# Two query tiles by two key tiles in the blocks of a feed-forward attention

## The diff under test

A unit of work is now two query tiles by one head pair, eight groups of two key tiles; a score matmul has 256 columns instead of 128, four in a group instead of eight. An accumulator holds the two heads of a pair for both tiles, so both tiles are finished together, after 16 groups. The rings of z and of turned z have four slots, outputs are emitted behind group 22, 30, ... instead of 18, 26, ..., and `add_output` follows two fixups later instead of one. At the end of a stage the last two outputs come after the last attend; the last norms of the next sequence come ahead of the last two additions.

```diff
+FFN_UNITS = [(two, hp) for two in range(NT // 2) for hp in range(2)]
+UNIT_GROUPS = NT // 2
+FFN_OUT_LAG = 22
...
 for _n in range(0, FFN_GROUPS, 2):
     FFN_RING += [("scores", _m) for _m in (_n + 3, _n + 4) if _m < FFN_GROUPS]
-    if _n % 8 == 2 and _n > 16:
-        FFN_RING.append(("out", _n // 8 - 2))
+    if _n % 8 == FFN_OUT_LAG % 8 and _n >= FFN_OUT_LAG:
+        FFN_RING.append(("out", (_n - FFN_OUT_LAG) // 8))
...
     def scores(n):
-        for j, hi in itertools.product(range(GROUP), range(2)):
-            hp, qt, kt = blocks[j]
-            i = t.matmul(pw[:, hi * 512 + j * 128:hi * 512 + (j + 1) * 128],
-                         k.ksel[hi * 64:(hi + 1) * 64, hp * S + kt * 128:hp * S + (kt + 1) * 128],
-                         k.qsel[hi * 64:(hi + 1) * 64, hp * S + qt * 128:hp * S + (qt + 1) * 128],
+        for j, hi in itertools.product(range(2), range(2)):
+            i = t.matmul(pw[:, hi * 512 + j * 256:hi * 512 + (j + 1) * 256],
+                         k.ksel[hi * 64:(hi + 1) * 64, hp * S + (kt0 + j) * 128:hp * S + (kt0 + j + 1) * 128],
+                         k.qsel[hi * 64:(hi + 1) * 64, hp * S + two * 256:hp * S + (two + 1) * 256],
...
     def attend(n):
+        u, kt0 = n // UNIT_GROUPS, 2 * (n % UNIT_GROUPS)
+        hp, m = FFN_UNITS[u][1], 16 * f + u
+        if kt0 == 0 and m >= 2:
+            t.wait_ge(k.ff, m - 1)
+        for j, side, hi in itertools.product(range(2), range(2), range(2)):
+            kt, h = kt0 + j, 2 * hp + hi
+            c0 = hi * 512 + j * 256 + side * 128
+            i = t.matmul(k.pb[u % 2][:, (2 * side + hi) * 65:(2 * side + hi + 1) * 65], pt[:, c0:c0 + 128],
+                         k.vstrips[:, h * 1040 + kt * 65:h * 1040 + (kt + 1) * 65],
+                         start=(kt == 0 and side == 0 and hi == 0), stop=(kt == NT - 1 and side == 1 and hi == 1))
+        if kt == NT - 1:
+            i.then_inc(k.fa, 1)
...
-        if n % 8 == 2 and n > 16:
-            pe_ffn_out(t, k, f, n // 8 - 2)
+        if n % 8 == FFN_OUT_LAG % 8 and n >= FFN_OUT_LAG:
+            pe_ffn_out(t, k, f, (n - FFN_OUT_LAG) // 8)
     attend(FFN_GROUPS - 1)
-    pe_ffn_out(t, k, f, NT - 2)
...
     for i in range(NT):
         fixup(i)
-        if i >= 1:
-            add_output(i - 1)
-        if ci == 0 and i >= 1:
-            norm_after(i - 1)
+        if i >= 2:
+            add_output(i - 2)
+        if ci == 0 and i >= 2:
+            norm_after(i - 2)
...
     if ci and b + 1 < NB:
         norm_next_batch(NT - 2)
-    add_output(NT - 1)
-    if ci == 0:
-        norm_after(NT - 1)
-    elif b + 1 < NB:
         norm_next_batch(NT - 1)
+    for i in (NT - 2, NT - 1):
+        add_output(i)
+        if ci == 0:
+            norm_after(i)
...
 def turn_z(q, k, f, i):
-    if i >= 3:
-        q.wait_ge(k.fo, 16 * f + i - 2)
-    q.dma_start_transpose(k.zt_ring[i % 3].rearrange("p (c t) -> p c t", c=2), k.z_ring[i % 3])._wait_ge(
-        k.ff, 16 * f + i + 1).then_inc(k.d_zf[i % 3], 16)
+    if i >= 4:
+        q.wait_ge(k.fo, 16 * f + i - 3)
+    q.dma_start_transpose(k.zt_ring[i % 4].rearrange("p (c t) -> p c t", c=2), k.z_ring[i % 4])._wait_ge(
+        k.ff, 16 * f + 2 * (i // 2) + 2).then_inc(k.d_zf[i % 4], 16)
```

More of the change, by code:

```diff
@@ L165, in __init__ @@
         self.wsel = self.wselg[:, 0:6144]
-        self.z_ring = [self.zstrip[:, i * 256:(i + 1) * 256] for i in range(3)]
-        self.zt_ring = [self.zstrip[:, 768 + i * 256:1024 + i * 256] for i in range(3)]
+        self.z_ring = [self.zstrip[:, i * 256:(i + 1) * 256] for i in range(4)]
+        self.z_pairs = [self.zstrip[:, i * 512:(i + 1) * 512] for i in range(2)]
+        self.zt_ring = [self.zstrip[:, 1024 + i * 256:1280 + i * 256] for i in range(4)]
         self.qsel = self.qk_strm[:, 0:4096]
@@ L204, in __init__ @@
         self.d_sel = [a(f"d_sel{i}") for i in range(6)]
-        self.d_zf = [a(f"d_zf{i}") for i in range(3)]
+        self.d_zf = [a(f"d_zf{i}") for i in range(4)]
         self.d_wo = a("d_wo")
@@ L272 @@
 GROUP = 4
-FFN_BLOCKS = [(hp, qt, kt) for qt in range(NT) for hp in range(2) for kt in range(NT)]
-FFN_GROUPS = len(FFN_BLOCKS) // GROUP
+FFN_UNITS = [(two, hp) for two in range(NT // 2) for hp in range(2)]
+UNIT_GROUPS = NT // 2
+FFN_GROUPS = len(FFN_UNITS) * UNIT_GROUPS
+FFN_OUT_LAG = 22
 QT_PAIRS = [(7, 8)] + [(15 - i, i) for i in range(7)]
@@ L385, in z_uses @@
 def z_uses(f, i):
-    return (6, 5, 5)[i % 3] * f + i // 3 + 1
+    return 4 * f + i // 4 + 1
 def core_buffer(k, kind, n):
@@ L450, in pe_router @@
         for half in range(2):
-            i = t.matmul(k.pb[6 + half][0:16, 0:512], k.ones16, k.acc[R % 2][:, half * 512:(half + 1) * 512],
+            i = t.matmul(k.pb[half][0:16, 0:512], k.ones16, k.acc[R % 2][:, half * 512:(half + 1) * 512],
                          start=True, stop=True)
@@ L545, in pe_ffn_out @@
     ffn_released(t, k, f, FFN_AT["out", i])
-    t.wait_ge(k.d_zf[i % 3], 16 * z_uses(f, i))
+    t.wait_ge(k.d_zf[i % 4], 16 * z_uses(f, i))
     ob = ffn_buffer(k, "out", i)
@@ L550, in pe_ffn_out @@
         for ch in range(2):
-            m = t.matmul(ob[:, cols], k.zt_ring[i % 3][:, ch * 128:(ch + 1) * 128],
+            m = t.matmul(ob[:, cols], k.zt_ring[i % 4][:, ch * 128:(ch + 1) * 128],
                          k.wo[:, ch * 1024 + half * 512:ch * 1024 + (half + 1) * 512], start=(ch == 0), stop=(ch == 1))
@@ L559, in scores @@
     def scores(n):
-        blocks = group_blocks(FFN_BLOCKS, n)
+        (two, hp), kt0 = FFN_UNITS[n // UNIT_GROUPS], 2 * (n % UNIT_GROUPS)
         pw = ffn_buffer(k, "scores", n)
         ffn_released(t, k, f, FFN_AT["scores", n])
-        for j, hi in itertools.product(range(GROUP), range(2)):
-            hp, qt, kt = blocks[j]
-            i = t.matmul(pw[:, hi * 512 + j * 128:hi * 512 + (j + 1) * 128],
-                         k.ksel[hi * 64:(hi + 1) * 64, hp * S + kt * 128:hp * S + (kt + 1) * 128],
-                         k.qsel[hi * 64:(hi + 1) * 64, hp * S + qt * 128:hp * S + (qt + 1) * 128],
+        for j, hi in itertools.product(range(2), range(2)):
+            i = t.matmul(pw[:, hi * 512 + j * 256:hi * 512 + (j + 1) * 256],
+                         k.ksel[hi * 64:(hi + 1) * 64, hp * S + (kt0 + j) * 128:hp * S + (kt0 + j + 1) * 128],
+                         k.qsel[hi * 64:(hi + 1) * 64, hp * S + two * 256:hp * S + (two + 1) * 256],
                          start=True, stop=True, tile_position=(hi * 64, 0))
@@ L606, in pe_ffn @@
     if ci:
+        pe_ffn_out(t, k, f, NT - 2)
         pe_ffn_out(t, k, f, NT - 1)
@@ L632, in pe_attn_qkv @@
         elif u == 1:
+            pe_ffn_out(t, k, f, NT - 2)
             pe_ffn_out(t, k, f, NT - 1)
-            t.wait_ge(k.fe, FFN_GROUPS * (f + 1))
+            t.wait_ge(k.fr, 16 * f + 14)
         elif u == 2:
@@ L828, in act_ffn_attn @@
     groups = LN_GROUPS[L] if L < 3 * NB else []
-    first = 8 * 1 + 4 if ci else 8 * 3 + 2
+    first = 8 * 2 + 2 if ci else 8 * 4
     log_at = {8 * (hi - 1) + first: (lo, hi) for lo, hi in groups if hi < NT and (ci or hi - lo == 2)}
@@ L1015, in dve_router @@
         v.wait_ge(r["gb"], R)
-    mean = k.pwide[0 if R % 2 else 3]
+    mean = k.pwide[0 if R else 3]
     if R % 2:
@@ L1090, in fixup @@
         v.reciprocal(rd[:, 0:4], ob[:, :, 64:65])._wait_ge(k.fa, m + 1).then_inc(*c.on(k.dve))
[L1091 to L1096, removed]
+        two, hp = FFN_UNITS[i]
+        v.tensor_tensor(rd[:, 4:8].rearrange("p (t h) -> p t h", t=2), rd[:, 0:4].rearrange("p (t h) -> p t h", t=2),
+                        k.gate_row[:, None, 2 * hp:2 * hp + 2].broadcast_to([128, 2, 2]), ALU.mult)._wait_ge(
+                            *c.at).then_inc(*c.on(k.dve))
+        gated = c.at
+        if hp == 0 and z_uses(f, 2 * two) > 1:
+            for tt in (2 * two, 2 * two + 1):
+                v.wait_ge(k.d_zf[tt % 4], 16 * (z_uses(f, tt) - 1))
+        out = k.z_pairs[two % 2].rearrange("p (t e) -> p t e", t=2)[:, :, hp * 128:(hp + 1) * 128]
+        v.tensor_tensor(out.rearrange("p t (h d) -> p t h d", d=64), ob[:, :, 0:64].rearrange("p (t h) d -> p t h d", t=2),
+                        rd[:, 4:8].rearrange("p (t h) -> p t h", t=2)[:, :, :, None].broadcast_to([128, 2, 2, 64]),
+                        ALU.mult)._wait_ge(*gated).then_inc(*c.on(k.ff))
     def add_output(i):
@@ L1145, in dve_ffn_attn @@
                 norm_next_batch(i - 2)
-            for j in ([0, 1] if i == 0 else [i + 1]):
-                if j < NT:
-                    stats_next_batch(j)
+            for j in ([0, 1], [2], [3], [])[i] if i < 4 else [i]:
+                stats_next_batch(j)
     if ci and b + 1 < NB:
         norm_next_batch(NT - 2)
-    add_output(NT - 1)
-    if ci == 0:
-        norm_after(NT - 1)
-    elif b + 1 < NB:
         norm_next_batch(NT - 1)
+    for i in (NT - 2, NT - 1):
+        add_output(i)
+        if ci == 0:
+            norm_after(i)
 def dve_ffn(v, k, c, b, ci):
@@ L1423, in pool_ffn @@
             if i % 2 == 0 and i:
```

(29 more changed lines are left out.)

## What the kernel has to compute

```python
def ffn(x):                                   # x: B, 2048 (S), 1024
    dist = softmax(mean(x @ Wr + br, axis=1)) # the router, one choice for a sequence
    top_vals, top_idx = top_k(dist, 4)
    g = gates of the four heads
    Qk, Kk, Vk = (proj(W, b)[top_idx] * g for W, b in (q, k, v))
    scores = einsum('bksd,bktd->bkst', Qk, Kk) / sqrt(64)
    out = einsum('bkst,bktd->bksd', softmax(scores), Vk)
    return out.reshape(B, S, 256) @ Wo + bo

x = x + 0.5 * ffn(layernorm(x))
x = x + differential_attention(layernorm(x))
x = x + 0.5 * ffn(layernorm(x))
```

## Baseline

| | |
|---|---|
| median of 3 runs | 1810.29 us (1808.55 to 1815.7) |
| the profiled execution, its time | 1804.22 us |
| its span | 1802.7 us |
| TensorE matmul busy | 1560.1 us (87%) |
| TensorE weight load busy | 1047.0 us (58%) |
| ScalarE busy | 1229.1 us (68%) |
| VectorE busy | 1173.3 us (65%) |
| chain that ended last, by engine | TensorE 56%, ScalarE 27%, DMA 6%, issue 4%, VectorE 4% |
| the exponentials of the four stages (L834) | 256 of 1136 ns and 172 of 1107 ns, besides a smaller group |
| their scores (L565) | 4096 matmuls, 64x128 |

### Its profile

One profiled execution on the slowest core, in us unless ns is written; L12 is line 12 of the kernel. 1 busy time (PEld: TensorE's weight loads), 2 busy tenths in 40 slices (PEclk: granted clock), 3 DMA queues, 4 the chain that ended last, 5 costly groups with the idle time before them and its releaser, 6 DMA issues.

```text
span 1802.7 us, 51984 instructions; the slowest of 8 cores (1788.7 to 1802.7 us)
## 1 busy us (share of the span) xinstructions
PE 1560.1 (87%) x21068; PEld 1047.0 (58%) x21068; DVE 1173.3 (65%) x2613; ACT 1229.1 (68%) x1532; POOL 476.9 (26%) x624
## 2 busy tenths in 40 slices
PE   5787789997899998788859877999889999979786
PEld 0265544445777887365535655444477888846554
DVE  6556778785567777465666377888756777766122
ACT  1159955557899996149931998555598899821996
POOL 2201100003347777201112010000133677651000
PEclk9899999998999999899979999999999999989998
DMA  9714832338122221415754365333551332141122
GB/s 225 114 32 85 134 69 80 88 82 190 30 45 43 49 44 33 77 49 141 179 136 86 66 123 98 77 85 86 152 93 32 49 50 43 32 71 25 44 81 91
DMA packets 264924, 148.95 MB, mean 83 GB/s; under 512 B 230308, under 2 KB 236468, under 8 KB 264696
## 3 DMA queue, kind: packets, MB, share of 16 engines
q1 hardware_dynamic: 230502, 71.61, 20.7%
q0 software_dynamic: 33088, 73.74, 17.3%
q10 hardware_dynamic: 1106, 0.28, 0.1%
HBM read 78.67 MB, written 33.62 MB: 62 GB/s over the span
## 4 chain that ended last, share of the span: by engine, by line
PE 56%; ACT 27%; DMA 6%; issue 4%; DVE 4%; POOL 2%; POOLq 0%; DVEq 0%
PE ps L619 18%; ACT reg_a L834 13%; PE ps L711 13%; PE ps L688 7%; ACT scr L834 6%; PE ps L667 5%; PE ps L510 3%; PE ps L526 3%; ACT pt L834 3%; PE ps L513 3%; ACT scr L912 3%; DMA big_b<-qk_strm 2%; ACT qk_strm L912 1%; PE ps L551 1%; DMA zstrip<-zstrip 1%
## 5 line engine op out<-in xcount | busy, mean ns | idle before, releaser
L912 ACT ACTIVATE scr<-ps 128x1024 bf16<-128x1024 f32 x364 | 354.6, 1033 | 51.7 <-PE ps L688 51.2
L565 PE MATMUL ps<-qk_strm 64*128 64x128 bf16 x4096 | 196.1, 220 | 84.7 <-ACT reg_a L834 39.0
L711 PE MATMUL ps<-big_b,scr 128*128 128x129 bf16 x2912 | 228.3, 224 | 17.8 <-DVE zstrip L1235 8.2
L834 ACT ACTIVATE reg_a<-ps 128x1024 bf16<-128x1024 f32 x256 | 237.1, 1136 | 3.3 <-PE ps L565 3.3
L619 PE MATMUL ps<-big_b,reg_a 128*128 128x512 bf16 x1024 | 226.6, 379 | 3.2 <-DVE zstrip L1094 3.2
L565 PEld LDWEIGHTS ps<-qk_strm 64*128 64x128 bf16 x4096 | 124.2, 95 | 149.8 <-issue 138.9
L711 PEld LDWEIGHTS ps<-big_b,scr 128*128 128x128 bf16 x2912 | 178.7, 99 | 43.7 <-issue 25.2
L912 ACT ACTIVATE qk_strm<-ps 128x1024 bf16<-128x1024 f32 x180 | 180.2, 1036 | 17.7 <-PE ps L688 17.3
L619 PEld LDWEIGHTS ps<-big_b,reg_a 128*128 128x128 bf16 x1024 | 100.0, 98 | 124.5 <-issue 4.1
L834 ACT ACTIVATE scr<-ps 128x1024 bf16<-128x1024 f32 x172 | 168.4, 1107 | 5.7 <-PE ps L565 5.7
L1476 POOL TENSOR_TENSOR scr<-scr,tri_bf 128x256 bf16<-128x256 bf16 x172 | 116.5, 681 | 173.2 <-ACT scr L912 173.0
(11 more groups left out here) (171 smaller groups left out, 2727.8 us busy)
## 6 DMA issues: line engine op xcount, KB each, us to landing
x_res<-x POOLq DMA_DIRECT2D x32, 512.0 KB, 8.0
y<-x_res POOLq DMA_DIRECT2D x32, 512.0 KB, 3.8
vhat_d<-vprod SPq DMA_DIRECT2D x32, 258.0 KB, 2.9
zstrip<-attn_wvT POOLq DMA_DIRECT2D x16, 512.0 KB, 4.0
qhat_d<-zstrip SPq DMA_DIRECT2D x32, 256.0 KB, 2.4
big_b<-vhat_d POOLq DMA_DIRECT2D x4, 1032.0 KB, 8.4
big_b<-attn_wqT POOLq DMA_DIRECT2D x16, 256.0 KB, 5.5
big_b<-attn_wkT POOLq DMA_DIRECT2D x16, 256.0 KB, 5.1
```

Source lines behind the costliest of these rows:

```text
L565: i = t.matmul(pw[:, hi * 512 + j * 128:hi * 512 + (j + 1) * 128], k.ksel[hi * 64:(hi + 1) * 64, hp * S + kt * 128:hp * S + (kt + 1) * 128 ...
L711: i = t.matmul(k.pb[m % 2][:, hi * 129:(hi + 1) * 129], k.p_core[n % 6][:, c0:c0 + 128], k.values(kt)[:, p * 129:(p + 1) * 129], start=(kt ...
L834: s.activation(out=k.p_ffn[ci][n % 6], in_=ffn_buffer(k, "scores", n), func=AF.Exp, scale=0.125)._wait_ge(k.fs, FFN_GROUPS * f + n + 1).th ...
L912: s.activation(out=k.p_core[n % 6], in_=core_buffer(k, "scores", n), func=AF.Exp, scale=0.125)._wait_ge(k.cs, CORE_GROUPS * b + n + 1).the ...
```

## Measured

Change in run time: +4.4%.

The changed kernel took 1894.92 us, the median of 4 runs, beside 1812.99 us for the kernel before; the ratio is 1.0445, with a 95% interval of 1.0405 to 1.0484.

A forecast was written before the change was run, and what follows sets the result against it. ScalarE's exponentials were taken to set the pace, delayed by late additions in the shared buffer ring: 87 - 8 - 6 + 2 = 75 us, less some 5 us of overlapping waits, on 1812.99 us gave 1880 us, range 1850 to 1902.

The forecast's parts named there:

- the ring of three: Feed-forward attention stages: scores and outputs share three PSUM buffers, so scores N+7 wait for the addition of an output to x.
- TensorE has slack: Four feed-forward attention stages: ScalarE sets the pace, so halving score matmuls and their weight loads buys nothing directly.
- A chain of 3.4 us: Attention stages: exponential N+4's end through scores, eight attends, fixup, addition and next scores, 3.4 us against ScalarE's 1.83 us in hand.
- The forecast's wait of 1.55 us: Attention stages: ScalarE idles about 1.55 us for each output, waiting for scores.
- Fourteen outputs that make ScalarE wait in each stage: Each of four attention stages: 14 outputs each idle ScalarE about 1.55 us, 56 waits in all.
- the 87 forecast: Four attention stages: 56 waits of 1.55 us each add 87 us.
- The ends of the stages: Last tiles' additions and norms leave the last fixup's path: 4 us back twice, 6 at the middle router, 2 lost at the kernel's end.
- 4 each at the ends of the first and the third stage: Stage ends: the fixup that releases the projections no longer follows the last tiles' additions and norms, 4 us back, twice.
- 6 ahead of the middle router: Behind the second stage: norms for the middle router's means now precede the last additions, 6 us back.
- 2 lost at the end of the kernel: Kernel end: the last two outputs come together, 2 us lost.
- Old waits hidden by the new ones: First stages: some 5 us of existing waits overlap the new ones and come off the loss.
- The other side that the forecast named: Attention stages: TensorE runs further ahead, additions come in time, only the tails remain: 1793 us; faster was given 0.06.

## Looking back

### Why the prediction was right

The forecast was 1880 us, between 1850 and 1902, and 0.91 for slower; the kernel took 1894.92 us.

**The main cause.** VectorE's program puts the addition of an output behind a fixup whose accumulator is finished only after the output. Until that addition is done, scores have no free buffer in the ring of three, so TensorE waits 1.91 us and ScalarE, which sets the pace, about 1.6 us at each of 13 outputs in each of four stages. With the addition put ahead of the fixup, and nothing else, the time fell from 1892.2 to 1800.97 us (both with plain copies for the transposing DMAs); the kernel before with the same copies took 1801.76 us. With the old blocks of one query tile by four key tiles put back and the late addition kept, it stayed at 1883.76 us, again with copies. So the order of two VectorE steps is the whole loss, and the block is worth nothing that these runs show.

**TensorE has slack, so fewer score matmuls buy nothing: right.** 4096 score matmuls of 128 columns became 2048 of 256. With the additions in time, the 127 exponentials of a stage that stand in one piece took 116.53 us, as before 0.92 us each.

**A chain of 3.4 us, from one exponential through the fixup and the addition to the next scores, against the two exponentials of 1.83 us that ScalarE has in hand: right.** From the end of an exponential (1778.90) to the next that had to wait (1782.37) the changed kernel took 3.47 us: 0.14 of handover, scores 0.40, attends 0.36, the fixup with its handovers 0.86, the addition 1.14, and 0.57 for handover and the scores. The forecast's wait of 1.55 us measured 1.64 there, and 20.3 us at the 13 outputs of the fourth stage, 1.56 each. A unit of eight exponentials became 1.75 us longer, for from start to end a broken row of eight takes more than the 7.34 us of an unbroken one, here 7.44. The Trainium skill (TensorE: Matmul & The Clock Gate, "Architectural detail: the array is 16× 32×32, not 1× 128×128") calls VectorE's queue a strict FIFO. The trace agrees: the output was ready at 1778.33 and VectorE idle, yet the addition began at 1780.58, behind the fixup.

**Fourteen outputs that make ScalarE wait in each stage: one too many.** The fourteenth is emitted behind group 126, and no scores are left to want its buffer. 52 waits at 1.75 us are 91 us instead of the 87 forecast.

**The ends of the stages: the terms were mis-sized, and on balance nothing came back.** The forecast took 12 us off: 4 each at the ends of the first and the third stage and 6 ahead of the middle router, less 2 lost at the end of the kernel. The scores that it took for the last of a stage were not: a further group followed at 915.37 us in the second stage before and at 1118.93 in the third, so the ends looked longer than they were. The last exponentials of the first and the third stage (start us, us), before and then after:

```profile
240.24 2.02 ACT L834 ACTIVATE scr<-ps 128x1024 bf16<-128x1024 f32 x2
...
1118.38 2.10 ACT L834 ACTIVATE scr<-ps 128x1024 bf16<-128x1024 f32 x2
```

```profile
259.70 1.94 ACT L837 ACTIVATE scr<-ps 128x1024 bf16<-128x1024 f32 x2
...
1173.61 1.94 ACT L837 ACTIVATE scr<-ps 128x1024 bf16<-128x1024 f32 x2
```

The third stage's projections began 3.1 us behind them before (1123.55) and 1.75 us now (1177.30), the first stage's 3.1 us before (245.33) and 3.1 us now (264.70): 1.3 us back instead of 8. The middle router's means came 15.2 us behind the last exponential before and 11.5 us now: 3.7 back instead of 6. At the end of the kernel the two last outputs together made 15.3 us into 20.25: 5 us lost instead of 2. Together that is nothing.

**Old waits hidden by the new ones: under-sized.** ScalarE had waited 15.8 us in all for scores in the four stages before, and 82.6 us after; the forecast took off 5 us for the old waits that the new ones would hide. With all of them hidden, 91 less 15.8 is 75 us. Measured by stage, from its first exponential to what follows, the four became 15.4, 15.3, 16.8 and 27.8 us longer, 75 us. The forecast's total of 70 us is near that by luck, for the 12 us of the stage ends and the overlap that is 11 us too small nearly cancel; the 87 us of waits, which carry it, are not luck. The profile's spans differ by 84.6 us; the other 9.4 us lie outside these stages, 4 of them ahead of the first exponential, and why is not settled by single traces.

**The other side that the forecast named** was 1793 us, if the additions came in time. Its stage ends alone give 1798; it took off the 5 us of hidden waits too, which would then have had nothing to hide behind. With the additions put in time the kernel took 1800.97 us, as long as the kernel before with the same copies.

### What to carry to other kernels

Where entries of different kinds share a ring of buffers, look at what each consumer stands behind in its engine's program: a step that needs work which the ring itself holds back makes the consumer late however idle its engine is. Price it against the work that the pacing engine still has in hand, here two exponentials of 0.92 us, not against the buffer count. And when a large rewrite is slower, swap the order alone and put the form alone back: one swap of two lines gave back 91 us here, and the new form was neither gain nor loss.

### What the runs showed of the hardware that was not expected

TensorE's granted clock falls behind two of every three of these waits. In the changed kernel it was 0.50, the lower of its two levels (1.2 and 2.4 GHz), from 1782.5 to 1785.0 us, right behind an idle 1.91 us, and 0.98 from 1785.6 to 1790 us; sixteen attends took 0.99 us in the first stretch and 0.59 in the second. Two units from one wait's end to the next (span; busy time of TensorE, its weight loads, VectorE, ScalarE and GpSimd; granted clock, DMA share, GB/s):

```profile
1772.86:1781.94 9.08, 6.17 (x101) 3.61 (x101) 1.90 (x4) 7.44 (x8) 0.53 (x1) 1.00 0.16 61
1781.94:1791.03 9.09, 7.06 (x100) 4.57 (x101) 1.90 (x4) 7.56 (x8) 0.53 (x1) 0.81 0.23 72
```

Both follow the same idle 1.91 us, and the first six units of the stage that begin with it had 0.81, 0.81, 1.00 and the same again; what decides between them is not shown. A unit took 9.07 to 9.10 us at either, so in the middle of the stage the lower clock cost nothing that shows. Over the fourth stage the clock was 0.88, beside 0.99 before and 1.00 with the addition put first. At a stage's end it may count: behind the last exponentials of the first stage it was 0.57 (259.5 to 263.3 us) and the projections began after 3.1 us, behind those of the third 1.00 (1173.5 to 1177 us) and 1.75 us. At the very end of the changed kernel the four matmuls of an output took 1.88 us at a granted clock of 0.50, behind an idle 3.3 us for their transposing DMA. They took as long, at 0.50, with the addition put first, behind an idle 4.6 us for a copy, so the waits for the additions have no part in that.

Plain copies instead of 256 transposing DMAs moved the whole kernel by half a per cent (0.9949, 0.9918 to 0.998), so the transpositions were nearly all off the path.
